# Attention product as 64x64 tiles with paired transposes, and two weight loads moved in the order of the first transfers

**Profile.** One profiled execution on the slowest core, in us unless ns is written; L12 is line 12 of the kernel. 1 busy time (PEld: TensorE's weight loads), 2 busy tenths in 40 slices (PEclk: granted clock), 3 DMA queues, 4 the chain that ended last, 5 costly groups with the idle time before them and its releaser, 6 DMA issues.

```text
span 174.0 us, 4565 instructions; the slowest of 8 cores (172.3 to 174.0 us)
## 1 busy us (share of the span) xinstructions
PE 164.5 (95%) x1470; PEld 134.6 (77%) x1470; DVE 126.7 (73%) x461; ACT 117.1 (67%) x406; POOL 104.7 (60%) x189
## 2 busy tenths in 40 slices
PE   6799998999999999999999998999999999999980
PEld 6589996679979778676997895999866667676880
DVE  0688867978337689897792795569878997793473
ACT  3173666888799896855974176398999766968200
POOL 1537975667661985771335032895999989984011
PEclk9957999999999999999999999999999999999998
DMA  6799991000699936810000006000000000010111
GB/s 142 207 304 344 332 321 46 6 0 0 202 229 363 144 56 138 216 70 4 0 2 0 0 4 226 23 0 0 4 0 2 4 2 0 4 60 0 64 60 62
DMA packets 8139, 15.83 MB, mean 91 GB/s; under 512 B 1970, under 2 KB 4658, under 8 KB 7476
## 3 DMA queue, kind: packets, MB, share of 16 engines
q1 hardware_dynamic: 7824, 15.45, 30.6%
q10 hardware_dynamic: 292, 0.09, 0.2%
HBM read 13.70 MB, written 1.84 MB: 89 GB/s over the span
## 4 chain that ended last, share of the span: by engine, by line
PE 83%; DVE 6%; ACT 3%; issue 2%; DMA 2%; POOL 2%; DVEq 0%; ACTq 0%; POOLq 0%
PE bank_q L1531 22%; PE bank_y L1747 22%; PE bank_s L1702 6%; PE bank_p L1712 6%; PE bank_o L1731 5%; PE bank_o L1727 4%; PE bank_q L1760 3%; PE bank_t L1531 3%; PE bank_y L1531 3%; DMA x_all<-in_x 2%; PE bank_t L1581 2%; ACT p_raw L843 2%; PE bank_q L1536 1%; DVE x_moments_sb L1147 1%; DVE y_t L1321 1%
## 5 line engine op out<-in xcount | busy, mean ns | idle before, releaser
L843 ACT ACTIVATE p_raw<-s_sb,neg_m 128x66 f32<-128x66 f32 (+1 forms) x128 | 46.5, 372 | 4.0 <-DVE neg_m L1260 3.6
L1531 PE MATMUL bank_q<-xt_h,wq_h 128*128 128x256 f32 x124 | 36.0, 290 | 0.2 <-issue 0.2
L1531 PE MATMUL bank_q<-xt_h,wq_l 128*128 128x256 f32 x124 | 35.0, 282 | 0.0
L1531 PE MATMUL bank_q<-xt_l,wq_h 128*128 128x256 f32 x124 | 34.9, 281 | 0.0
L569 POOL TENSOR_TENSOR p_sb<-p_raw,rden 128x256 f32<-128x256 f32 x32 | 20.8, 649 | 19.8 <-DVE rden L1267 19.3
L560 POOL TENSOR_TENSOR bias_g<-bias,mask_row 128x260 f32<-128x260 f32 x32 | 22.4, 700 | 4.7 <-DVE neg_m L1251 3.4
L843 ACT ACTIVATION_READ_ACCUMULATOR p_raw<-s_sb,neg_m 128x1 f32 x128 | 24.9, 195 | 0.0
L1747 PE MATMUL bank_y<-wo_h,ot_h 128*128 128x512 f32 x56 | 24.3, 435 | 0.3 <-DVE y_t L1321 0.3
L1531 PEld LDWEIGHTS bank_q<-xt_h,wq_h 128*128 128x128 f32 x124 | 23.4, 189 | 0.4 <-issue 0.4
L1531 PEld LDWEIGHTS bank_q<-xt_l,wq_h 128*128 128x128 f32 x124 | 23.5, 189 | 0.0
L1531 PEld LDWEIGHTS bank_q<-xt_h,wq_l 128*128 128x128 f32 x124 | 23.3, 188 | 0.0
(11 more groups left out here) (155 smaller groups left out, 376.3 us busy)
## 6 DMA issues: line engine op xcount, KB each, us to landing
raw<-in_wq SPq DMA_DIRECT2D x8, 512.0 KB, 10.7
wo_raw<-in_wo SPq DMA_DIRECT2D x4, 1024.0 KB, 6.8
x_all<-in_x SPq DMA_DIRECT2D x4, 256.0 KB, 9.7
w_sb<-in_w SPq DMA_DIRECT2D x1, 1024.0 KB, 14.0
bias<-in_bias SPq DMA_DIRECT2D x2, 392.0 KB, 10.4
bias_table<-net SPq DMA_DIRECT2D x1, 768.0 KB, 11.0
out_x<-x_all SPq DMA_DIRECT2D x3, 256.0 KB, 2.0
raw<-in_wkv SPq DMA_DIRECT2D x2, 256.0 KB, 6.4
```

What stands on the lines that cost most here:

```text
L843: last = act.activation(p_raw[:, g % 2, lo:hi], s_sb[:, g % 2, lo:hi], ACT.Exp, bias=neg_m[:, h:h + 1], scale=-1.0 if layer_of(n) == 0 els ...
L1531: last = pe.matmul(to, a, b, start=(k == 0), stop=(k == len(passes) - 1))
```

**Timings so far.**

| what | value |
|---|---|
| median of 3 runs | 176.62 us (175.38 to 177.21) |
| the profiled execution | 175.93 us, span of its slowest core 174.0 us |
| busy, share of the span | PE 95%, DVE 73%, ACT 67%, POOL 60% |
| chain that ended last | PE 83%, DVE 6%, ACT 3%, issue 2%, DMA 2%, POOL 2% |
| in that chain | L1702 6%, L1712 6%, L1731 5%, L1727 4% |
| TensorE's waits with a named releaser | 4.5 us in all, the longest 1.5 us at the start |

**Reference program.**

```python
xn = layernorm(x, g_in)
q = (xn @ Wq).reshape(b, n, H, DH).transpose(0, 2, 1, 3) * scale
k, v = split(xn @ Wkv)                       # one head for all 16
k = concatenate([null_kv[0], k]); v = concatenate([null_kv[1], v])
sim = einsum('bhid,bjd->bhij', q, k) + bias  # causal mask, key mask
attn = softmax(sim)
out = einsum('bhij,bjd->bhid', attn, v)
x = x + layernorm(out.reshape(b, n, H * DH) @ Wo, g_out)
```

**Change tried.**

- The attention product of a half is 12 matmuls with 64 keys x 64 output rows and 128 columns, in four quadrants of TensorE's array (key rows by group, output rows by head), where it was one of 128 keys x 128 rows x 256 columns and two of 128 keys x 64 rows x 256 columns. Two passes over the two halves of the keys add up in PSUM.
- For this, p_sb is laid out by half, head, block and group, so that one 128-wide transpose carries 64 keys of both groups. A half's six transposes come together and wait for both groups; ScalarE copies them in one instruction of 128x768 instead of two of 128x384. bank_p and bank_o become one tensor of two banks, bank_op, that both the transposes and the product write: the transposes wait for VectorE's low part of the half before.
- v holds 64 columns for each half of the keys, is no longer padded with zeros, and its memset of 128x1536 is gone.
- The first keys' and values' weights are loaded from ScalarE's queue, ahead of the columns, and the third query group's weights ahead of the bias and the mask.
- The filler transposes ahead of the first projection are 12 instead of 4.
- The lists of all four engines are reordered around the half-wise transposes.

```diff
-        v = sb("v", [P, B, 3, P])
+        v = sb("v", [P, B, 2, DH])
...
-        p_sb = sb("p_sb", [P, 2, PW])
-        pt = sb("pt", [P, G, PW])
+        p_sb = sb("p_sb", [P, 2, 2, 3, 2, HALF])
+        pt = sb("pt", [P, 2, 2, PW])
...
-        bank_p = psum("bank_p")
         bank_q01 = ctx.enter_context(nc.psum_tensor("bank_q01", [P, 2, 512], F32))
         bank_q = [bank_q01[:, 0, :], bank_q01[:, 1, :]]
-        bank_o = psum("bank_o")
+        bank_op = ctx.enter_context(nc.psum_tensor("bank_op", [P, 2, 512], F32))
+        bank_o = bank_op[:, 0, :]
...
             load_x(0)
             load_x(1)
-            load_wkv(0)
             load_wq(0, 0)
             load_wq(0, 1)
+            load_wq(0, 2)
             load_bias0(0)
             load_mask(0)
-            load_wq(0, 2)
             load_wq(0, 3)
...
             def normalise(n, g):
 
                 pool.wait_ge(rden_ready[g], n + 1)
-                wait(pool, pt_psum[other(g)], since_other(g, n))
-                of, to, r = p_raw[:, g % 2, :], p_sb[:, g % 2, :], rden[:, HG * g:HG * (g + 1)].unsqueeze(2)
-                pool.tensor_tensor(to[:, 0:2 * P].rearrange("p (e j) -> p e j", e=2), low_blocks(of)[:, :, 2:LOW],
-                                   r[:, 0:2, :].broadcast_to([P, 2, P]), ALU.mult)
-                pool.tensor_tensor(to[:, 2 * P:PW].rearrange("p (e j) -> p e j", e=2), up_blocks(of)[:, :, 2:UP],
+                wait(pool, pt_psum[g // 2], n)
+                of, r = p_raw[:, g % 2, :], rden[:, HG * g:HG * (g + 1)].unsqueeze(2)
+                to = p_sb[:, g // 2, :, :, g % 2, :]
+                pool.tensor_tensor(to[:, :, 0:2, :], low_blocks(of)[:, :, 2:LOW].rearrange("p e (b j) -> p e b j", b=2),
+                                   r[:, 0:2, :].unsqueeze(3).broadcast_to([P, 2, 2, HALF]), ALU.mult)
+                pool.tensor_tensor(to[:, :, 2, :], up_blocks(of)[:, :, 2:UP],
                                    r[:, 2:4, :].broadcast_to([P, 2, HALF]), ALU.mult).then_inc(p_ready[g], 1)
...
+            def load_first_key_weights():
+
+                act.dma_start(raw_group(KEYS), wkv[0].rearrange("p (c n) -> p c n", c=KC)).then_inc(wkv_loaded[0], 16)
...
-            def copy_p(n, g):
-
-                act.wait_ge(pt_psum[g], n + 1)
-                wait(act, pv_psum[g // 2], n)
-                act.activation(pt[:, g, :], bank_p[:, 0:PW], ACT.Copy).then_inc(pt_ready[g], 1)
+            def copy_p(n, half):
+
+                act.wait_ge(pt_psum[half], n + 1)
+                wait(act, pv_psum[half], n)
+                act.activation(pt[:, half, :, :], bank_op[:, :, 0:PW], ACT.Copy).then_inc(pt_ready[half], 1)
 
             def split_o(n, half):
 
                 act.wait_ge(pv_psum[half], n + 1)
                 wait(act, wo_half[half], n)
-                act.activation(ot_h[:, 4 * half:4 * half + 4, :], bank_o[:, :].rearrange("p (c t) -> p c t", c=4),
+                act.activation(ot_h[:, 4 * half:4 * half + 4, :].rearrange("p (g r) t -> p g (r t)", g=2), bank_op[:, :, 0:2 * P],
                                ACT.Identity, bias=null_v_col).then_inc(ot_h_ready[half], 1)
...
+            load_first_key_weights()
             load_columns()
             load_net_in()
             load_exponentials()
...
             copy_p(0, 0)
-            exps(0, 2)
+            exps(0, 3)
+            output_weights(0, 2)
+            split_o(0, 0)
+            exps(1, 0)
+            net_tanh(1, TP2, bank_y)
+            exps(1, 1)
...
                 dve.memset(kt[:, :, :, :], 0.0).then_inc(kt_cleared, 1)
-                dve.memset(v[:, :, :, :], 0.0).then_inc(v_cleared, 1)
                 dve.memset(head_ones[:, :], 0.0).then_inc(head_ones_ready, 1)
...
-                dve.wait_ge(v_cleared, 1)
                 dve.wait_ge(rows_loaded, 16)
                 to = v[:, 2 * (s % 2):2 * (s % 2) + 2, :, :]
                 of = bank_t[:, 2 * P:4 * P].rearrange("p (a k) -> p a k", a=2)[:, :, DH:P]
                 base = null_v.unsqueeze(1).broadcast_to([P, 2, DH])
-                for half in range(2):
-                    cols = slice(half * DH, (half + 1) * DH)
-                    dve.tensor_tensor(to[:, :, half, cols], of, base, ALU.subtract)
-                for half in range(2):
-                    r = slice(half * DH, (half + 1) * DH)
-                    last = dve.tensor_tensor(to[r, :, 2, r], of[0:HALF, :, :], base[0:HALF, :, :], ALU.subtract)
+                for keys in range(2):
+                    for half in range(2):
+                        k, r = slice(keys * HALF, (keys + 1) * HALF), slice(half * HALF, (half + 1) * HALF)
+                        last = dve.tensor_tensor(to[r, :, keys, :], of[k, :, :], base[k, :, :], ALU.subtract)
                 last.then_inc(v_ready_of_pair, 1)
...
             def split_o(n, half):
                 cs = slice(4 * half, 4 * half + 4)
 
                 dve.wait_ge(ot_h_ready[half], n + 1)
-                dve.scalar_tensor_tensor(out=ot_l[:, cs, :], in0=bank_o[:, :].rearrange("p (c t) -> p c t", c=4),
-                                         scalar=null_v_col, in1=ot_h[:, cs, :].bitcast(F32),
+                hi, lo = (t[:, cs, :].rearrange("p (g r) t -> p g (r t)", g=2) for t in (ot_h, ot_l))
+                dve.scalar_tensor_tensor(out=lo, in0=bank_op[:, :, 0:2 * P], scalar=null_v_col, in1=hi.bitcast(F32),
                                          op0=ALU.add, op1=ALU.subtract).then_inc(ot_ready[half], 1)
...
                 for _ in range(times):
-                    pe.transpose(bank_p[:, 0:P], ident[:, :], ident[:, :])
+                    pe.transpose(bank_op[:, 1, 0:P], ident[:, :], ident[:, :])
...
-            def transpose_p(n, g):
-
-                pe.wait_ge(p_ready[g], n + 1)
-                wait(pe, pt_ready[(g + 3) % G], n if g == 0 else n + 1)
-                for k in range(PW // P):
-                    cols = slice(k * P, (k + 1) * P)
-                    last = pe.transpose(bank_p[:, cols], p_sb[:, g % 2, cols], ident[:, :])
-                last.then_inc(pt_psum[g], 1)
-
-            def attend(n, half):
-
-                pe.wait_ge(pt_ready[2 * half + 1], n + 1)
-                pe.wait_ge(pt_ready[2 * half], n + 1)
-                pe.wait_ge(v_ready_of_pair, pair_of(n) + 1)
+            def transpose_p(n, half):
+
+                pe.wait_ge(p_ready[2 * half + 1], n + 1)
+                pe.wait_ge(p_ready[2 * half], n + 1)
                 wait(pe, ot_ready[1 - half], n + half)
                 if n == 0 and half == 0:
                     pe.wait_ge(net_step, SILU1)
-                gs = slice(2 * half, 2 * half + 2)
-                o = bank_o[:, :].rearrange("p (g r u i) -> p g r u i", g=2, r=2, u=2)
-
-                up = pt[:, gs, 2 * P:PW].rearrange("p g (r i) -> p g r i", r=2)
-                pe.matmul(o[:, :, :, 0, :], v[:, row_of(n), 2, :], up, start=True, stop=True)
                 for e in range(2):
-                    r, cols = slice(e * DH, (e + 1) * DH), slice(e * P, (e + 1) * P)
-                    p = pt[:, gs, cols].rearrange("p g (r i) -> p g r i", r=2)
-                    last = pe.matmul(o[r, :, :, 1, :], v[:, row_of(n), e, r], p, start=True, stop=True)
+                    for b in range(3):
+                        last = pe.transpose(bank_op[:, e, b * P:(b + 1) * P],
+                                            p_sb[:, half, e, b, :, :].rearrange("p g j -> p (g j)"), ident[:, :])
+                last.then_inc(pt_psum[half], 1)
+
+            def attend(n, half):
+
+                pe.wait_ge(pt_ready[half], n + 1)
+                pe.wait_ge(v_ready_of_pair, pair_of(n) + 1)
+                for b, (keys, u) in enumerate(((0, 1), (1, 1), (0, 0))):
+                    for g in range(2):
+                        k = slice(g * HALF, (g + 1) * HALF)
+                        for e in range(2):
+                            o = bank_op[e * DH:(e + 1) * DH, g, 0:2 * P].rearrange("p (r u i) -> p r u i", r=2, u=2)
+                            p = pt[k, half, e, b * P:(b + 1) * P].rearrange("p (r i) -> p r i", r=2)
+                            last = pe.matmul(o[:, :, u, :], v[k, row_of(n), keys, :], p, start=(b != 1), stop=(b != 0))
                 last.then_inc(pv_psum[half], 1)
...
             net_positions()
-            idle(4)
+            idle(12)
             project_first_keys_values()
             project_first_queries()
...
             attend(6, 1)
-            transpose_p(7, 0)
             output(6, 0)
             output(6, 1)
             output(6, 2)
-            transpose_p(7, 1)
+            transpose_p(7, 0)
             output(6, 3)
             output(6, 4)
             attend(7, 0)
-            transpose_p(7, 2)
             output(6, 5)
             output(6, 6)
-            transpose_p(7, 3)
             output(6, 7)
+            transpose_p(7, 1)
             output_last(0, 0)
             output_last(0, 1)
+            output_last(1, 0)
             attend(7, 1)
-            output_last(1, 0)
```

(285 more changed lines are left out.)

111 lines of the change are left out of this document (43 added, 68 removed).

**Effect.** Run time went up by 4.9%.

The changed kernel took 185.16 us (183.93 to 185.95, 4 runs) against 176.51 us before: 1.049 times as long, 95% interval 1.041 to 1.058. It is slower by 8.7 us. The profiled execution took 185.63 us; the spans of its cores go from 175.2 to 183.7 us, where those of before went from 172.3 to 174.0 us. Every ratio here is taken against runs of the kernel before made beside it, without runs over 1.5% above the fastest of their own kernel or with the cores of one die at a lower granted clock.

What follows compares the result with a forecast made beforehand. The prediction took TensorE to bound the kernel (busy 95% of the span, 83% of the last chain). Product, shared banks, fillers and start summed as 176.6 - 5.8 + 1.4 + 1.0 - 0.6 = 172.6 us, between 169.0 and 176.8.

Steps and rivals of the forecast that it cites:

- TensorE's waits are short: Whole kernel: TensorE, busy 95% of the span, waits little, so a shorter attention product gains nearly its own time.
- the tiled product saves 0.36 us a half, 5.8 us in all: Attention product, 16 halves: 24 records at 0.026 us, about 0.65 us, replace 1.01 us on the chain.
- the shared banks cost 1.4 us in the busy stretches: Transposes and product sharing banks, above all at layer two's start: a quarter of the gain lost, 1.4 us.
- The strongest way to a slower kernel: Shared-bank chain stalls TensorE 0.5 us at most halves, fillers cost 2.1 us: 179 us; slower by over 1%, chance 0.10.
- eight more fillers cost 1.0 us, if the clock rises at the same moment: Kernel start at half clock: eight more fillers take about 2.1 us, half of it lost, 1.0 us.
- the earlier third group's weights and the missing memset give a better start, 0.6 us: Kernel start: the earlier third weights and the missing memset allow for a better start, 0.6 us gained.

**Why the prediction of a faster kernel was wrong.**

The prediction was 172.6 us, and the kernel took 185.2 us. The main cause is one entry in ScalarE's list. The reordering put the copy of layer two's first output weights ahead of the copy of item 2's second half of transposed probabilities. Those weights had not landed: on the slowest core ScalarE stood idle for 8.9 us on their transfer, and TensorE for 7.2 us on ScalarE, with a half clock behind it. With that entry alone moved back the kernel took 177.4 us, 7.8 us less.

**That TensorE's waits are short, so that a shorter product is worth nearly its own time wherever its neighbours keep up.** This is the step that failed. The short waits were true of the trace of before, and the prediction carried them over to four reordered lists; of what could make the neighbours late it weighed only the shared banks. It did not set the new place of each entry that waits for a transfer against the time at which that transfer lands. The rows for that were in the trace of before, SyncE's queue and then ScalarE:

```profile
52.21 0.67 SPq L492 DMA_DIRECT2D bias_table<-net  x1
63.21 5.13 SPq L445 DMA_DIRECT2D bias<-bias_table  x8
...
69.02 1.29 SPq L417 DMA_DIRECT2D wo_raw<-in_wo  x1
```

```profile
83.88 1.06 ACT L761 ACTIVATE wo_h<-wo_raw 128x1024 fp32r<-128x1024 f32 x1
```

SyncE issued these weights at 69.0 us and ScalarE took them up at 83.9 us. The new list asked for them at the end of item 2's first half, near 74 us. Loads of this kind took 6.8 us to land there (the median of four), so by these rows alone ScalarE would have stood about 2 us, an estimate; the rest of the 8.9 us is the later transfer.

**Why the transfer was also later than before.** VectorE's low part of the fourth output chunk, for which SyncE's queue waits, ended at 48.9 instead of 42.8 us in the slowest cores, since the reordered list puts the network's table and other work ahead of it. So 3.25 MB of loads went out directly ahead of the table's store, which took 16.1 us on the slowest core (13.5 to 16.1 on the eight) where it had taken 10.1 to 11.0 us, and the weights behind it were issued at 75.1 instead of 69.0 us. That the loads ahead made the store longer is likely and not shown: no run took them apart. With those low parts moved forward and ScalarE's list left alone the weights landed 3.3 us earlier on the slowest core, the store still took 15.6 us, and the kernel took 181.9 us. A list that does not ask early is not hurt by a late transfer: with the entry alone moved back the weights were issued at 74.8 us on the slowest core, about as late as in the changed kernel, and TensorE's wait for the copy was 0.4 us.

**That the tiled product saves 0.36 us a half, 5.8 us in all.** The direction was right and the size was off. Seen between two output products, the slot shrank from 1.34 to 1.14 us: 0.20 us a half, 3.2 us for 16. The prediction priced the new product by its records, 24 at 0.026 us, from 32 records of the scores in 0.84 us. But the scores' records have 130 and 66 columns, 3,136 in all, and the product's 24 have 128, 3,072 in all. By columns the same row gives 0.82 us, which is what was measured. Against the 1.01 us by which the old product moved the chain before, that leaves 0.19 us a half, so the count of columns accounts for the whole miss. Between the same neighbours the old product by itself took 1.10 us and the new one 0.81 us, 0.29 us less; 0.09 us of that goes at the entry, as the new one begins 0.33 us and not 0.24 us after the pass ahead. On that entry the Trainium skill, TensorEngine Tiling (Array Packing), Key Properties, says that changing the tiling mode drains the engine; the trace agrees with a cost of that kind, though no run here took the mode change away. With all the delays removed (the output weights' entry back, 4 fillers, the first keys' weights behind x) the kernel took 173.7 us against 175.7 us beside it, 0.988 times (0.983 to 0.993): 2.0 us by the medians, 1.2 to 3.0 us by the interval, of the 3.2 us by the slots.

**That the shared banks cost 1.4 us in the busy stretches.** They cost hardly anything that can be seen. With the weights' entry moved back, the transposes waited 0.2 us in all for VectorE's low part, and the product 0.4 us for its single copy. The strongest way to a slower kernel that the prediction named was stalls by the shared banks, with the fillers at their full cost, at 179 us; the kernel did end slower, but by another way.

**That eight more fillers cost 1.0 us, if the clock rises at the same moment.** With 4 instead of 12 the kernel took 176.6 instead of 177.4 us, 0.8 us less. The term was about right, and the fillers did not end the low stretch early: on the core of the changed kernel with the longest low stretch the granted clock was 0.50 from 10 to 18 us.

**That the earlier third group's weights and the missing memset give a better start, 0.6 us.** The start got worse, by a load to which the prediction gave no term. The first keys' weights on ScalarE's queue start beside x, which every core needs first, and the statistics of the second x begin 1.5 to 2.0 us later on average of the cores. With this load alone moved, the old kernel took 179.3 us instead of 175.7; with it alone put back, the changed kernel with the output weights' entry back and 4 fillers fell from 176.6 to 173.7 us. The Trainium skill, DMA: Bandwidth & Descriptors, "Issuing engines are not separate DMA queues", has it that transfers started by different engines end up on the same 16 DMA engines and interleave; the traces agree in that x lands later: the slowest core's first statistics ended a wait for x at 5.7 us with the second queue and at 4.7 us without it. The earlier third group's weights were worth nothing that the runs can tell, and the missing memset was not tried alone.

In one line: 176.5 us before, less 2.8 us for the product and the lists, plus 2.9 us for the second queue, 0.8 us for the fillers and 7.8 us for the output weights' entry make 185.2 us. The last three are differences between successive runs, and the 2.8 us are what is left over (2.0 us against the runs of before made beside the last of them), so the sum is no check of its own.

**What to carry to other kernels.**

An engine with a fixed list waits for everything in front of an entry, so after a reordering, compare for each entry that waits for a transfer the time at which it is now reached with the time at which that transfer lands, and put it behind whatever the critical engine needs next. A transfer that nobody needs yet should not start on a second queue beside one that everybody needs. When a row of one tiled product is used to price another, count columns over all records, and measure the old and the new one between the same neighbours.

**What was not expected of the hardware.**

- A load of 256 KB on a second queue, started beside two of 256 KB that were in flight on the first, made the second of those usable 1.5 to 2.0 us later on average and the kernel 2.9 us longer (3.6 us in the kernel before); the place of 512 KB further back in the first queue made no difference that could be told.
- Four quadrants of 64x64 ran at the same rate in both uses, 3,136 record-columns in 0.84 us and 3,072 in 0.82 us, about 3,700 to the microsecond, whether a record had 66, 128 or 130 columns.
- A wait of TensorE costs more than itself. Between item 4's and item 7's transposes of x, the kernel with the 7.2 us wait took 40.6 us and the one without it 31.3 us: 9.3 us for 7.2, with the granted clock at 0.50 after the wait.
